# Storing expert outputs at their tokens' places with indirect stores, and a shared inner layer computed transposed

## What was changed

Each token and choice gets a number, twice the token plus the choice. In the attention stage GpSimd scatters, beside each row, that number into a second DRAM tensor with the same row index, so that four indirect DMAs go out for each batch where two did. In the expert stage SyncE loads a tile's 128 numbers beside its rows, VectorE puts aside the rows that an expert's overlapping last tile repeats, and GpSimd stores the tile's outputs with one indirect DMA for each tile to the numbered rows; ScalarE's plain store of the tile goes. The work on row numbers by GpSimd goes as well. In the last stage SyncE loads both outputs of each token with one plain DMA for each batch, and the two gathers go. SyncE starts this stage's loads after all expert outputs have landed. The shared expert's two inner products are computed with the hidden dimension on the partitions, in four matmul calls of 128 columns where there were two of 256, so that a TensorE transpose and a ScalarE copy for each batch go.

```diff
@@ GpSimd, attention stage
+            def scatter(b):
+                ...
+                after(pool, S["slot_done"], b)
+                after(pool, S["placed"], b)
+                after(pool, sent, b.before(1), 64)
+                stand(b)
+                for k in range(TOP_K):
+                    row = bass.IndirectOffsetOnAxis(ap=slot_int[b.slot4][:, k:k + 1], axis=0)
+                    g.indirect_dma_start(xs_dram[:, :], row, xn2[b.slot4][:], None).then_inc(sent, 16)
+                    g.indirect_dma_start(place_dram[:, :], row, place[b.slot4][:, k:k + 1], None).then_inc(sent, 16)
+            def number_places(b):
+                g.tensor_scalar(place[b.slot4][:], place[b.slot4][:], float(4 * TOP_K * P), None,
+                                ALU.add).then_inc(S["placed"], 1)
@@ GpSimd, after the attention stage
-            def rows_for_gather(b):
-                ...
-            def last_step(i):
-                ...
-                for k, (dst, signal) in enumerate(((first, first_in), (second, second_in))):
-                    g.indirect_dma_start(dst[i.slot4][:], None, ys_dram[:, :], bass.IndirectOffsetOnAxis(
-                        ap=gather_row[i.slot4][:, k:k + 1], axis=0)).then_inc(signal[i.slot4], 16)
+            def tile_step(i):
+                after(pool, S["ye_done"], i)
+                after(pool, S["dest_done"], i)
+                after(pool, stood_y, i.before(1))
+                g.tensor_tensor(spare_y[:], minus_half[:], minus_half[:], ALU.add).then_inc(stood_y, 1)
+                g.indirect_dma_start(
+                    ys_dram[:, :], bass.IndirectOffsetOnAxis(ap=dest[i.slot8][:, 0:1], axis=0),
+                    ye[i.slot4][:], None).then_inc(ye_out[i.slot4], 16)
@@ SyncE
+                sp.dma_start(dest_row[i.slot8][:], place_dram[bass.ds(first_rows[i.slot4], P), :]
+                             ).then_inc(dest_in[i.slot8], 16)
...
+            for n in range(4):
+                sp.wait_ge(ye_out[n], TILES // 4 * 16)
             def last_step(i):
...
+                    sp.dma_start(pair[i.slot4], ys_dram[bass.ds(i.number * (TOP_K * P), TOP_K * P), :].rearrange(
+                        "(p k) d -> p k d", k=TOP_K)).then_inc(pair_in[i.slot4], 16)
@@ ScalarE
-                    act.dma_start(rows(ys_dram, y), ye[y.slot][:]).then_inc(ye_out[y.slot], 16)
...
-                    copy(hsh_t[h.slot][:], pe_h[h.slot]).then_inc(S["hsh_kept"], 1)
@@ VectorE, expert stage
+                    landed(dve, dest_in, i)
+                    landed(dve, ye_out, i.before(8))
+                    v.tensor_tensor(dest[i.slot8][:], dest_row[i.slot8][:], aside[:, bass.ds(i.number, 1)],
+                                    ALU.max).then_inc(S["dest_done"], 1)
...
-                    landed(dve, ye_out, d.before(2))
-                    v.tensor_copy(ye[d.slot][:], pe_y[d.slot]).then_inc(S["ye_done"], 1)
+                    landed(dve, ye_out, d.before(4))
+                    v.tensor_copy(ye[d.slot4][:], pe_y[d.slot]).then_inc(S["ye_done"], 1)
@@ TensorE, last stage
-                    t_(pe_h[h.slot], hsh[h.slot][:], ident[:]).then_inc(S["hsh_turned"], 1)
...
-                    for c in range(DC):
-                        m = mm(pe_gu[t.slot], xn3_t[t.slot][:, c, :], gu_sb[:, c, :], c == 0, c == DC - 1)
+                    for half in range(2):
+                        for c in range(DC):
+                            m = mm(pe_gu[t.slot][:, half * P:(half + 1) * P], gu_sb[:, c, half * I:(half + 1) * I],
+                                   xn3_t[t.slot][:, c, :], c == 0, c == DC - 1)
```

More of the change, by code:

```diff
@@ L120, in xattn_moe_kernel @@
     FILLS = 8
-    TABLE_STEPS = 16
-    STAIR_STEPS = 4
+    TABLE_STEPS = 18
     QUAD = 4 * P
@@ L127, in xattn_moe_kernel @@
     xs_dram = nc.dram_tensor("expert_in", [E * REGION, D], fp32).ap()
-    ys_dram = nc.dram_tensor("expert_out", [TILES * P, D], fp32).ap()
+    place_dram = nc.dram_tensor("place", [E * REGION, 1], i32).ap()
+    PLACES = TOP_K * TOKENS
+    ys_dram = nc.dram_tensor("expert_out", [PLACES + (TILES + E) * P, D], fp32).ap()
     x1_dram = nc.dram_tensor("after_attention", [TOKENS, D], fp32).ap()
@@ L171, in xattn_moe_kernel @@
         region_start = sb("region_start", [P, E])
-        slot_all = sb("slot_all", [P, BATCHES, TOP_K])
-        expert_all = sb("expert_all", [P, BATCHES, TOP_K])
+        place = [sb(f"place{n}", [P, TOP_K], i32) for n in range(4)]
+        nowhere = sb("nowhere", [E, P], i32)
         kept = sb("kept", [P, BATCHES, 4])
@@ L181, in two @@
             return [sb(f"{name}{n}", shape, dt) for n in range(2)]
-        spare_pool, spare_dve = two("spare_pool", [P, 1]), two("spare_dve", [P, 1])
+        spare_pool, spare_y, spare_dve = sb("spare_pool", [P, 1]), sb("spare_y", [P, 1]), two("spare_dve", [P, 1])
         x_sb = [sb(f"x_sb{n}", [P, D]) for n in range(8)]
@@ L216, in xattn_moe_kernel @@
         rank2 = two("rank2", [P, TOP_K, E])
+        slot_f, expert_f = two("slot_f", [P, TOP_K]), two("expert_f", [P, TOP_K])
         slot_int = [sb(f"slot_int{n}", [P, TOP_K], u32) for n in range(4)]
@@ L227, in xattn_moe_kernel @@
         back = sb("back", [P, E])
[L228 to L232, removed]
         ones_e = sb("ones_e", [P, E])
@@ L251, in xattn_moe_kernel @@
         te, ge, he, he_t = (carved(v_room, 6 * D + 2 * n * I, 2, (P, I)) for n in range(4))
[L252 to L257, removed]
+        tsh, gsh, hsh_t = (carved(v_room, 11 * D + 2 * n * I, 2, (P, I)) for n in range(3))
+        dest_row, dest = ([sb(f"{name}{n}", [P, 1], i32) for n in range(8)] for name in ("dest_row", "dest"))
+        aside = sb("aside", [P, TILES])
+        tile_number = sb("tile_number", [P, TC])
+        repeated = sb("repeated", [P, TC])
+        repeated_rep = sb("repeated_rep", [P, TC, P])
+        pair = carved(q_room[0], 0, 4, (P, TOP_K, D))
         x1_back, both = carved(q_room[1], 0, 4), carved(q_room[1], 4 * D, 4)
@@ L262, in xattn_moe_kernel @@
         part, part2 = carved(k_room[1], 0, 2), carved(k_room[1], 2 * D, 2)
-        ye = carved(k_room[1], 4 * D, 2)
+        ye = carved(k_room[1], 4 * D, 4)
         ps_s = pb("ps_s", [P, 4, 512])
@@ L293, in xattn_moe_kernel @@
         zeroed = sem("zeroed")
-        stood = [sem(f"stood{n}") for n in range(2)]
-        sent = [sem(f"sent{n}") for n in range(2)]
+        stood, stood_y = sem("stood"), sem("stood_y")
+        sent, unplaced = sem("sent"), sem("unplaced")
         x_in = [sem(f"x_in{n}") for n in range(8)]
@@ L308, in xattn_moe_kernel @@
             rank_done rank2_done slotf_done slot_done
-            negated counted packed_done table tables_turned tables_kept shift_done gate_done
+            negated counted packed_done table tables_turned tables_kept gate_done
+            placed dest_done repeated_spread aside_done
             xe_turned xe_kept ge_made te_done ge_done he_done he_turned he_kept ye_made ye_done
             centred_done xn3_done both_done xn3_turned xn3_kept gsh_made tsh_done gsh_done hsh_done
-            hsh_turned hsh_kept shared_made gather_row_done part_done part2_done
+            shared_made part_done part2_done
             total_done""".split()
@@ L315, in xattn_moe_kernel @@
         xe_in = [sem(f"xe_in{n}") for n in range(4)]
-        ye_out, total_out = ([sem(f"{name}{n}") for n in range(2)] for name in ("ye_out", "total_out"))
-        x1_in, first_in, second_in = (
-            [sem(f"{name}{n}") for n in range(4)] for name in ("x1_in", "first_in", "second_in"))
+        total_out = [sem(f"total_out{n}") for n in range(2)]
+        ye_out, x1_in, pair_in = ([sem(f"{name}{n}") for n in range(4)] for name in ("ye_out", "x1_in", "pair_in"))
+        dest_in = [sem(f"dest_in{n}") for n in range(8)]
         block = stack.enter_context(nc.Block())
@@ L376, in fill @@
                 sp.wait_ge(consts, 2)
+                if n == 0:
+                    sp.dma_start(place_dram.rearrange("(e r) o -> e (r o)", e=E)[:, 0:P], nowhere[:]).then_inc(unplaced, 16)
                 for e in range(2 * E * n // FILLS, 2 * E * (n + 1) // FILLS):
@@ L407, in _ @@
                 sp.wait_ge(x1_out[n], BATCHES // 2 * 16)
-            for n in range(2):
-                sp.wait_ge(sent[n], 16 * BATCHES)
+            sp.wait_ge(sent, 64 * BATCHES)
             sp.wait_ge(S["tables_kept"], 2)
@@ L418, in tile_step @@
                 after(sp, S["xe_turned"], i.before(4))
+                after(sp, S["dest_done"], i.before(4))
                 sp.dma_start(xe[i.slot4][:], xs_dram[bass.ds(first_rows[i.slot4], P), :]
                              ).then_inc(xe_in[i.slot4], 16)
-            for_all_steps(sp, TILES, 0, tile_step, 4)
+                sp.dma_start(dest_row[i.slot8][:], place_dram[bass.ds(first_rows[i.slot4], P), :]
+                             ).then_inc(dest_in[i.slot8], 16)
+            for_all_steps(sp, TILES, 0, tile_step, 8)
+            for n in range(4):
+                sp.wait_ge(ye_out[n], TILES // 4 * 16)
```

(100 more changed lines are left out.)

9 lines of the change are left out of this document (1 added, 8 removed).

## What the kernel has to compute

```python
# 16384 tokens of 256 numbers, 16 heads, 16 experts, inner size 128
x = x + cross_attention(layernorm(x), ctx)             # 128 sequences of 128 tokens
h = layernorm(x)
logits = sigmoid(h @ gate_w + gate_b)
expert_values, expert_indices = top_k(logits, k=2)
expert_values /= sum(expert_values)
expert(e) = (silu(h @ wg[e]) * (h @ wu[e])) @ wd[e]
shared    = (silu(h @ shared_wg) * (h @ shared_wu)) @ shared_wd
out = h + shared + sum over k of expert_values[k] * expert(expert_indices[k])
```

## Baseline

| what | value |
|---|---|
| median of 3 runs | 2085.4 us (2084.04 to 2085.65) |
| the profiled execution's own time | 2084.58 us |
| its span in the profile | 2082.7 us |
| busy over the span: PE, DVE, ACT, POOL | 1815.7, 1549.8, 1024.5, 922.6 us |
| POOL busy in the expert stage, 1231 to 1724 us | 63.03 of 493.00 us |
| POOL busy in the last stage, 1735 to 2083 us | 282.40 of 348.00 us |

### One profiled run, no edit

How to read it: one execution, slowest core, us unless ns; L and a number is a source line. 1 busy time by engine, 2 the same in 40 slices (tenths; PEclk the granted TensorE clock), 3 DMA queues, 4 the chain that set the end, 5 groups by cost and what they waited for, 6 DMA issues and landing times.

```text
span 2082.7 us, 67221 instructions
## 1 busy us (share of the span) xinstructions
PE 1815.7 (87%) x17573; PEld 1301.4 (62%) x17574; DVE 1549.8 (74%) x6269; ACT 1024.5 (49%) x2593; POOL 922.6 (44%) x1507
## 2 busy tenths in 40 slices
PE   4699999999999999999999859999999998777776
PEld 2466666666666666666666647777777775444444
DVE  3588888888887888888888866566665666777777
ACT  1355555555555555555555523333333335666665
POOL 2155544554454455445455468000000005888887
PEclk9899999999999999999999979999999999999999
DMA  7756555655665565556655324444444445666666
GB/s 230 198 170 177 165 173 167 177 168 157 177 170 164 167 176 170 159 174 169 173 169 162 107 77 145 143 146 142 147 142 143 146 144 162 196 195 195 198 196 181
DMA packets 255129, 344.51 MB, mean 165 GB/s; under 512 B 36387, under 2 KB 222116, under 8 KB 246692
## 3 DMA queue, kind: packets, MB, share of 16 engines
q1 hardware_dynamic: 191140, 238.53, 39.3%
q0 software_dynamic: 24576, 67.14, 11.3%
q10 hardware_dynamic: 39168, 35.67, 4.9%
HBM read 194.40 MB, written 146.80 MB: 164 GB/s over the span
## 4 chain that ended last, share of the span: by engine, by line
PE 41%; issue 26%; DVE 18%; POOL 9%; DMA 2%; SPq 1%; DVEq 1%; POOLq 1%; ACT 0%; ACTq 0%
PE b L1020 21%; PE ps_s L1020 14%; DVE neg_max L749 7%; POOL q_room L558 5%; DVE qk_lo L796 4%; PE ps_s L1181 3%; DVE x L770 2%; PE b L1193 1%; POOL gather_row L544 1%; POOL expert_in L487 1%; PE b L1143 1%; DVE max_parts L760 1%; DVE stats L776 1%; DVEq L47 1%; DVE o_rec L783 1%
## 5 line engine op out<-in xcount | busy, mean ns | idle before, releaser
L749 DVE TENSOR_REDUCE neg_max<-ps_s 128x8 f32<-128x1024 f32 x256 | 301.4, 1219 | 173.2 <-PE ps_s L1020 173.2
L474 POOL TENSOR_TENSOR mv<-ve,minus_half 128x1 f32<-128x1 f32 x256 | 142.6, 557 | 466.0 <-DVE ve L723 466.0
L487 POOL DMA_INDIRECT expert_in<-xn,slot_int x256 | 258.9, 1011 | 77.7 <-issue 77.6
L1020 PE MATMUL ps_s<-eg_sb,v_room 128*128 x1088 | 285.4, 385 | 1.1 <-DVE v_room L966 0.8
L580 ACT ACTIVATE probs<-ps_s 128x1024 f32<-128x1024 f32 x256 | 248.1, 1021 | 71.2 <-PE ps_s L1020 71.2
L558 POOL DMA_INDIRECT q_room<-expert_out,gather_row x256 | 252.6, 987 | 59.6 <-issue 41.2
L544 POOL COPY gather_row<-out_row 128x2 uint32 (+1 forms) x128 | 29.9, 234 | 435.6 <-DMA expert_out<-k_room 435.0
L959 DVE COPY v_room<-b 128x128 f32<-128x128 f32 x272 | 79.3, 291 | 174.3 <-PE b L1193 174.2
L568 ACT ACTIVATE v_room<-ps_s 128x256 f32<-128x256 f32 x272 | 104.3, 383 | 204.9 <-PE ps_s L1181 204.8
L1020 PEld LDWEIGHTS ps_s<-eg_sb,v_room 128*128 128x128 f32 x1088 | 186.5, 191 | 23.4 <-issue 9.3
L568 ACT ACTIVATE v_room<-b 128x256 f32<-128x256 f32 (+1 forms) x256 | 82.1, 321 | 201.3 <-PE b L1020 194.2
(11 more groups left out here) (167 smaller groups left out, 4173.3 us busy)
## 6 DMA issues: line engine op xcount, KB each, us to landing
v_room<-expert_in SPq DMA_DIRECT2D x272, 128.0 KB, 2.1
expert_out<-k_room ACTq DMA_DIRECT2D x272, 128.0 KB, 1.7
k_room<-halves SPq DMA_DIRECT2D x128, 256.0 KB, 4.1
q_room<-halves SPq DMA_DIRECT2D x128, 256.0 KB, 3.7
halves<-qk_hi SPq DMA_DIRECT2D x192, 128.0 KB
x_sb<-in_x SPq DMA_DIRECT2D x128, 128.0 KB, 4.1
c_t<-in_ctx_t SPq DMA_DIRECT2D x32, 512.0 KB, 5.9
halves<-qk_lo SPq DMA_DIRECT2D x128, 128.0 KB
```

The source lines that it names most:

```text
L474: g.tensor_tensor(target[b.slot][:, 2:3], source[b.slot][:], minus_half[:], ALU.pow).then_inc(done, 1)
L487: g.indirect_dma_start(xs_dram[:, :], bass.IndirectOffsetOnAxis(ap=slot_int[b.slot4][:, k:k + 1], axis=0), xn2[b.slot4][:], None).then_inc ...
L749: v.tensor_reduce(neg_max[s.slot][:, pair:pair + 2, :], ps_s[:, pair:pair + 2, :].rearrange("p r (c t) -> p r c t", c=HC), axis=AX.X, op=A ...
L1020: return t.matmul(dst, left, right, start=first, stop=last, skip_group_check=shared)
```

## Measured

Slower: a run takes 15.5% more time than it did.

The changed kernel takes 2407.31 us (median of 4 runs, 2400.66 to 2412.57) against 2084.72 us: ratio 1.1548, 95% interval 1.1516 to 1.1581. It is 323 us slower. The profiled execution took 2405.34 us, with a span of 2402.9 us.

The account below looks back on a forecast made before the run. GpSimd's gathers were taken to pace the last stage, with VectorE next, and TensorE was 93% busy in the expert stage. The sum was 2085 - 32 + 6 + 7 = 2066 us, between 2044 and 2087.

Parts of the forecast that it names:

- Attention stage, forecast +7 us: Attention stage: two more indirect DMAs, some 2.2 us a batch on GpSimd, nearly always hide, except at the drain; about 7 us lost.
- The way to the other side that was named: Attention stage: scatters overflow GpSimd's gap, delaying VectorE's square root; 0.3 us in 128 steps, 38 us, about 2104 us; slower 0.15.
- Last stage, forecast 32 us gained, 6 us lost at its start: Last stage: without GpSimd's gathers a batch falls from 2.67 to 2.42 us, gaining 32 us; later loads and pipeline fill lose 6.
- Transition, forecast 6 us lost: Start of last stage: loads wait for the last expert output, and the pipeline fills afterwards; about 6 us lost.
- expert stage, no change: Expert stage: TensorE 93% busy; indirect stores, about 1.4 us of GpSimd per 1.8 us tile, and VectorE's extra operation hide.

## Review

### Why the prediction was wrong

The forecast was 2066 us, faster; measured were 2407 us. The main cause is that the added 4-byte scatters write close together in DRAM and land late: a batch's 256 numbers go into 16 regions, one for each expert, on average 16 neighbouring words in each. With the numbers put 512 bytes apart, and the waits, the order and the size of the writes left as they were, the kernel took 2206 us instead of 2407 us. The second cause is the order of SyncE's list in the last stage: with it alone changed, so that the reload of a batch goes out first and two batches ahead, the kernel took 2281 us. With both edits it took 2090 us.

- **Attention stage, forecast +7 us, measured +251 us.** This step failed. The prediction counted only the issue time of two further indirect DMAs on GpSimd, 2.2 us against a gap of 2.46 us, and put their landing at nothing. The new code waits, ahead of each batch's scatters, until all four of the previous batch have landed. The kernel before waited too, for each choice's own scatter, but that wait never bound: its row scatters landed 4.6 us after their issue in the median, and a batch took 8.75 us. In the changed kernel the last of the four scatters began 4.3 us after GpSimd took up a batch (in one step read), and all had landed 6.1 us after that (median of the 73 batches between 300 and 1100 us; 5.15 and 5.79 us in two chains of waits). Together that is 10.4 of the 10.6 us that a batch took in the median. In all GpSimd waited 304 us for the landing, and VectorE 298 us for the square root behind. With the numbers apart the landing took 3.5 us, and the same wait cost 24 us.
- **The slow landing is not confined to the wait.** With the scatters counted on two semaphores, so that GpSimd waited for the batch before the previous one, that wait vanished, but only 121 us came back: SyncE then waited 5.2 us each time for the landing of the query and key halves in place of 1.7 us, and TensorE stood 95.5 us for them. With the numbers apart SyncE's waits were back at 1.8 us. The 8 KB packets of SyncE's DMA queue between 300 and 1100 us tell the same: their median stayed near 0.5 us, but the longest took 1.4 us before, 4.4 us in the changed kernel and 1.7 us with the numbers apart. None took over 2 us before, 37 of 4736 did in the changed kernel, 475 of 5086 with two semaphores, and none with the numbers apart.
- **The way to the other side that was named** was that the scatters do not fit into GpSimd's gap, at 0.3 us a batch, 38 us in all. It was not the main cause, but it may be in what is left. With the numbers apart and SyncE reordered the median batch took 8.80 us, so in most steps the added issue time did hide; yet the attention stage ended 60 us later than before. About 11 us of that had passed before the first scatter (117.3 us against 106.4 us), and 14 us came in the last 15 batches. VectorE waited 51.9 us for the square root, against 3.6 us before. No run tests what made up these 60 us.
- **Last stage, forecast 32 us gained, 6 us lost at its start, measured 59 us lost.** That GpSimd's gathers set its pace, and that VectorE would be next, was right: with SyncE reordered VectorE is busy 211.5 of 230 us and a batch takes 2.14 us, better than the 2.42 us forecast. What failed was reading the new stage by busy time alone. The expert-output load was put into SyncE's in-order list between a reload and the next, and it waits for VectorE's late part2, a wait that stood in GpSimd's list before: 132 us in 95 waits between 2050 and 2350 us. The next reload, its 2.5 us and the inner layer then hang on that wait, and a batch took 3.11 us by the span of the matmuls. Reordering alone gave 127 us back.
- **Transition, forecast 6 us lost; expert stage, no change.** Right in kind: the stretch from the first expert matmul to the first shared one grew by 10 us, of which the matmuls themselves are 5 us. GpSimd was busy 159 of 250 us there and did not hold TensorE up.

That the kernel with both edits ends at 2090 us, near the forecast, does not confirm the sum: its attention stage was 60 us longer than before and its last stage 61 us shorter, and neither size had been forecast.

TensorE's granted clock between 300 and 1100 us averaged 1.00 of full speed before, 0.94 in the changed kernel and 0.99 with the numbers apart, most of the time at 2.4 GHz and the rest at 1.2 GHz. GpSimd's issue and landing alone make up the batch time of the changed kernel, so the lower clock is not needed to explain it.

On the fixed cost of a DMA, the Trainium skill (DMA: Bandwidth & Descriptors, section Anatomy of one DMA — SWDGE (gpsimd) path) gives about 2 us, most of it the receipt of the write, as nearly constant. One row scatter in the drain of the kernel before, which landed 2.30 us after its issue, agrees; over its whole attention stage the row scatters' 4.6 us does not, nor do the 6.1 us of the neighbouring 4-byte writes, and the measurement decides. The same page (section Specifications) says that transfers under 512 bytes are read, modified and written back. Writes of 4 and of 512 bytes at the same distance gave 2206 and 2202 us, so size alone cost nothing that shows here.

What in the memory or the DMA engines makes such writes slow stays open. The padding moved neighbouring numbers apart and the experts' regions with them, from 64 KB to 8 MB, and the runs do not separate the two. No other distance than 4 and 512 bytes was measured; a kernel with 64 bytes was prepared and gave no time.

### What to carry to other kernels

Before a scatter of small items goes into a pipeline, ask where its items lie in DRAM: padding the rows to 512 bytes took 201 us off the changed kernel, although its first scatter then went out about 11 us later. When a load with a late wait goes into an in-order list, follow the loop through everything behind it in that list; busy time by engine does not show such a loop. A change that hides a wait may leave its cause in place: look for who else waits longer than before.

### What the runs showed of the hardware

- A batch's scatters, with 256 numbers of 4 bytes in 16 runs of on average 16 neighbouring words, had landed 6.1 us after the last one's issue began, against 3.5 us at 512 bytes' distance (medians between 300 and 1100 us). With two semaphores SyncE waited three times as long for other stores to land as before (236 us over 45 waits against 94 us over 54); at 512 bytes' distance it was 93 us over 52.
- A scatter of 128 rows of 1 KB landed 2.30 us after its issue in the drain of the kernel before, while the median of all such scatters there was 4.6 us.
- An indirect DMA of 128 rows occupied GpSimd for about the same time with 4 bytes a row (958 ns) as with 1 KB a row (1018 ns) in the changed kernel, with 0.30 us of issue time between two.
- Four fp32 matmul calls of 128 columns (8 in the trace) took 1.16 us in the median batch of the changed kernel, and 1.05 us with SyncE reordered; two of 256 (4 in the trace) took 1.13 us before. The narrower form did not hold up the stage.
